# Input projection from tile 5 on as three products of split operands

**Trace summary.** The page is one execution under the profiler, slowest core; times in us unless marked ns, Lnnn a source line. Parts: engine busy times, 40 slices in busy tenths (PEclk is TensorE's granted clock), DMA queues, the critical chain, the costliest instruction groups (busy, mean ns, idle before and its releaser), DMA issues.

```text
span 628.8 us, 10725 instructions; the slowest of 8 cores (613.3 to 628.8 us)
## 1 busy us (share of the span) xinstructions
PE 602.9 (96%) x3520; PEld 370.2 (59%) x3520; DVE 476.1 (76%) x739; ACT 345.7 (55%) x845; POOL 405.3 (64%) x377
## 2 busy tenths in 40 slices
PE   6997899999999999999999999999999999999996
PEld 5873556565575666556565666656565665454543
DVE  2778685775768878696868878696868878999874
ACT  1454748366383756738493756738494756352301
POOL 2718586938559585867859585767859586646200
PEclk9866778888899999999999999999999999999999
DMA  8812331131211313122121312123121312222201
GB/s 216 299 46 83 111 96 37 61 123 34 75 43 61 126 51 101 35 75 98 55 77 61 125 51 90 46 73 101 59 73 60 110 49 72 66 82 80 88 4 50
DMA packets 32551, 50.99 MB, mean 81 GB/s; under 512 B 9440, under 2 KB 11104, under 8 KB 32496
## 3 DMA queue, kind: packets, MB, share of 16 engines
q1 hardware_dynamic: 32496, 50.31, 25.4%
HBM read 20.91 MB, written 4.19 MB: 40 GB/s over the span
## 4 chain that ended last, share of the span: by engine, by line
PE 73%; DVE 7%; ACT 7%; issue 6%; POOL 4%; DMA 1%; SPq 0%; DVEq 0%; ACTq 0%; POOLq 0%
PE py L605 16%; PE wb L475 13%; PE wb L645 13%; PE wb L546 10%; PE px L590 7%; DVE st L1388 5%; POOL dx L1158 3%; PE py L619 2%; PE wb L519 2%; ACT cf L948 2%; ACT xn L864 2%; PE px L502 2%; PE wb L575 1%; PE py L502 1%; PE wb L527 1%
## 5 line engine op out<-in xcount | busy, mean ns | idle before, releaser
L1388 DVE CUSTOM_DVE_ANT_0 st<-px,st,lim 128x1024 f32<-128x1024 f32 x254 | 329.5, 1338 | 79.4 <-PE px L590 78.9
L605 PE MATMUL py<-st,lhc 128*32 128x512 f32 x1024 | 129.1, 623 | 3.1 <-issue 2.4
L475 PE MATMUL wb<-xt,win 128*128 128x256 f32 x416 | 106.6, 407 | 0.0
L1084 POOL TENSOR_TENSOR tap<-tap,later 128x512 f32<-128x512 f32 x78 | 94.1, 1206 | 4.1
L475 PEld LDWEIGHTS wb<-xt,win 128*128 128x128 f32 x416 | 80.0, 200 | 18.3 <-issue 8.1
L590 PE MATMUL px<-stack,cf 32*128 32x512 f32 x512 | 78.4, 507 | 6.4 <-DVE st L1388 5.5
L948 ACT ACTIVATE cf<-wb 64x512 fp32r<-64x512 f32 x64 | 38.0, 593 | 48.6 <-PE wb L575 47.5
L590 PEld LDWEIGHTS px<-stack,cf 32*128 32x128 f32 x512 | 31.4, 186 | 56.4 <-issue 35.8
L826 ACT ACTIVATE later<-wb,early_consts 128x256 f32<-128x256 f32 x156 | 64.2, 508 | 0.0
L605 PEld LDWEIGHTS py<-st,lhc 128*32 128x32 f32 x1024 | 27.6, 111 | 60.6 <-issue 59.6
L546 PE MATMUL wb<-wg_hi,xg_hi 128*128 128x512 f32 x128 | 57.4, 449 | 2.4 <-ACT xn L905 1.4
(11 more groups left out here) (173 smaller groups left out, 1016.3 us busy)
## 6 DMA issues: line engine op xcount, KB each, us to landing
stack<-xhi SPq DMA_DIRECT2D x256, 64.0 KB, 1.9
stack<-xn SPq DMA_DIRECT2D x224, 32.0 KB, 1.8
res<-in_xtok SPq DMA_DIRECT2D x16, 256.0 KB, 3.0
out<-res SPq DMA_DIRECT2D x16, 256.0 KB, 2.3
xt<-in_xT SPq DMA_DIRECT2D x7, 512.0 KB, 4.3
sg<-in_xgate SPq DMA_DIRECT2D x13, 256.0 KB, 2.9
st<-in_w_gate SPq DMA_DIRECT2D x4, 512.0 KB, 13.0
win<-in_w_in SPq DMA_DIRECT2D x3, 512.0 KB, 9.2
```

What stands on the lines that cost most here:

```text
L475: mm = nc.tensor.matmul(wb[bank][:, part * CH:(part + 1) * CH], win[:, q, kd, part * P:(part + 1) * P], xt[f % 2][:, kd, :], start=(kd == ...
L605: mm = nc.tensor.matmul(py[sg_ * QROWS:(sg_ + 1) * QROWS, h * HALF:(h + 1) * HALF], lhc[T % 2][:, sg_, u, :], state(u, s, g)[:, h * HALF:( ...
L1084: nc.gpsimd.tensor_tensor(acc, acc, later[q % 2][tap - 1][:, :, :, 0:n].rearrange("p k n x -> p (k n) x"), ALU.add)\
L1388: nc.vector._custom_dve(ADD_SAT, out=state(u, s, g), in0=px[g][:], in1=before, s0=lim[T % 2][:, 0, col:col + 1], s1=lim[T % 2][:, 1, col:c ...
```

**Timings so far.**

| | before |
|---|---|
| time, median of 2 runs | 631.3 us |
| profiled execution, its own time | 630.54 us |
| its span (slowest core, core 5) | 628.8 us |
| spans of the other cores | 613.3 to 628.5 us |
| busy TensorE / VectorE / ScalarE / GpSimd | 602.9 / 476.1 / 345.7 / 405.3 us |
| records of input_blocks (line 475) | 416 matmuls, busy 106.6 us |
| DMA | 50.99 MB, mean 81 GB/s |
| TensorE's share of the chain that ended last | 73% |

**Task.**

```python
xr, gate = jnp.split(x @ W_in.T, 2, axis=-1)          # the input projection is the half xr
xr = xr + t_emb[:, None, :]
xc = silu(causal_conv4(xr, W_conv) + b_conv)
xn = layernorm(xc) * ln_g + ln_b
Bm, Cm, dt = jnp.split(xn @ W_xproj.T, 3, axis=-1)
dt = jnp.tanh(dt @ W_dt.T + b_dt) * 0.01
Ad = 1.0 + dt * -jnp.tanh(A_log)
Bd = Bm * jnp.minimum(norm(xn), 1.0)
# over the steps: h = clip(h * ad + bd * x_t, -10, 10); y_t = C_t . h
y = ys + D * xn
return x + y * silu(gate) @ W_out.T
```

**Change tried.** Chunks 4 to 7 (tiles 5 to 12) take the input projection as three fp32r products of 256 columns, high x high, high x low and low x high, in place of one fp32 product. The high and low parts of the weights are made in tiles 1 to 4, one quarter in each, in the buffers of the split gated rows (`yt_hi` on ScalarE, `yt_lo` on GpSimd), and stored to a buffer in HBM. From tile 5 on two quarters' parts lie where `win` lay (the `ring`, two slots of 1 MB), and each slot is loaded again after its quarter is used. A chunk of x is loaded into `xt[0]`; ScalarE writes its high part where `xt[1]` lay, GpSimd the remainder over `xt[0]`. So a chunk can be loaded only when the one before has been used up. In even tiles GpSimd's `add_residual` moves behind the second `convolve`, and `low_chunk` comes last. The new semaphores and the drawing of the HBM buffer are left out here.

```diff
+SPLIT = 4
+FIRST_SPLIT_TILE = TPC * SPLIT - 3
+def last_part(T, slot):
+    f, q = chunk_part(T - 1)
+    return f, q + slot
 # buffers
-        win = sb("win", [P, KI // 2, KD, CH])
+        win, ring = in_place_of("ring", "win", [P, KI // 2, KD, CH])
-        xt = [sb(f"xt{b}", [P, KD, CH]) for b in range(2)]
+        (xt[0] and chunk_lo share their place, xt[1] and chunk_hi theirs)
 # the queue (SyncE)
-                    sp.wait_ge(*filled("xr", f - 2, 3))
-                sp.dma_start(xt[f % 2][:], xT[f]).then_inc(xt_loaded[f % 2], 16)
+                    sp.wait_ge(*filled("xr", f - 2 if f <= SPLIT else f - 1, 3))
+                b = f % 2 if f < SPLIT else 0
+                sp.dma_start(xt[b][:], xT[f]).then_inc(xt_loaded[b], 16)
+            def store_parts(q):
+                for part, (source, ready) in enumerate(((yt_hi, win_high), (yt_lo, win_low))):
+                    sp.wait_ge(ready, q + 1)
+                    sp.dma_start(win_parts[:, q, part]..., source[:]...).then_inc(parts_stored, 16)
+            def load_ring(T, slot):
+                f, q = chunk_part(T)
+                q += slot
+                if T == FIRST_SPLIT_TILE:
+                    sp.wait_ge(*filled("xr", SPLIT - 1, 2 * slot + 1))
+                    sp.wait_ge(win_low, 2 * slot + 2)
+                    sp.wait_ge(parts_stored, 32 * (slot + 1))
+                else:
+                    sp.wait_ge(*filled("xr", *last_part(T, slot)))
+                for part in range(2):
+                    sp.dma_start(ring[:, 2 * slot + part]..., win_parts[:, q, part]...).then_inc(ring_loaded[slot], 16)
                 ...
+                if T == FIRST_SPLIT_TILE:
+                    load_ring(T, 1)
+                if FIRST_SPLIT_TILE <= U < QUIET:
+                    load_ring(U, 0)
                 if T > 0 and T % TPC == 0 and T // TPC + 2 < CHUNKS:
                     load_chunk(T // TPC + 2)
                 if U < TILES:
                     stack_first(U)
                 ...
+                if 1 <= T <= KI // 2:
+                    store_parts(T - 1)
+                if FIRST_SPLIT_TILE < U < QUIET:
+                    load_ring(U, 1)
                 if V >= 0:
                     store(V)
 # TensorE, input_blocks(f, q, part)
+                    if f >= SPLIT:
+                        pe.wait_ge(ring_loaded[q % 2], 32 * (2 * (f - SPLIT) + q // 2 + 1))
+                if f >= SPLIT:
+                    high, low = (ring[:, 2 * (q % 2) + i, :, part * P:(part + 1) * P] for i in range(2))
+                    for kd in range(KD):
+                        for w, x in ((high, chunk_hi), (high, chunk_lo), (low, chunk_hi)):
+                            mm = nc.tensor.matmul(wb[bank][:, part * CH:(part + 1) * CH], w[:, kd, :], x[:, kd, :], ...)
-                for kd in range(KD):
+                for kd in range(KD if f < SPLIT else 0):
 # ScalarE
             def copy_yg(h, V):
                 act.wait_ge(yg_turned, 2 * V + h + 1)
+                if 1 <= V <= KI // 2 and h == 0:
+                    act.wait_ge(parts_stored, 32 * V)
+            def high_win(q):
+                act.wait_ge(*filled("ou", q))
+                wait_above_zero(act, parts_stored, 32 * q)
+                nc.scalar.activation(yt_hi[:]..., win[:, q]..., ACT.Copy).then_inc(win_high, 1)
+            def high_chunk(f):
+                act.wait_ge(xt_loaded[0], 16 * (f - SPLIT + 3))
+                nc.scalar.activation(chunk_hi[:], xt[0][:], ACT.Copy).then_inc(chunk_high, 1)
                 ...
                 scale_taps(q + 1, f)
+                if T % 2 == 0 and SPLIT <= T // 2 + 2 < CHUNKS:
+                    high_chunk(T // 2 + 2)
                 copy_out(V)
                 silu_gate(0, T)
+                if T <= KI // 2:
+                    high_win(T - 1)
                 high_coefs(U)
 # GpSimd
+            def low_win(q):
+                pool.wait_ge(win_high, q + 1)
+                nc.gpsimd.tensor_tensor(yt_lo[:]..., win[:, q]..., yt_hi[:]..., ALU.subtract).then_inc(win_low, 1)
+            def low_chunk(f):
+                pool.wait_ge(chunk_high, f - SPLIT + 1)
+                nc.gpsimd.tensor_tensor(chunk_lo[:], xt[0][:], chunk_hi[:]..., ALU.subtract).then_inc(chunk_low, 1)
                 ...
                 low_part(U)
-                add_residual(V)
+                if T % 2 == 1:
+                    add_residual(V)
+                    if T <= KI // 2:
+                        low_win(T - 1)
                 convolve(q + 1, f)
+                if T % 2 == 0:
+                    if T <= KI // 2:
+                        low_win(T - 1)
+                    add_residual(V)
+                    if SPLIT <= T // 2 + 2 < CHUNKS:
+                        low_chunk(T // 2 + 2)
 # VectorE, low_yg
+                if 1 <= V <= KI // 2 and h == 0:
+                    dve.wait_ge(parts_stored, 32 * V)
```

More of the change, by code:

```diff
@@ L85, in bank_use, with build @@
     raise KeyError(key)
-def build(nc, xT, xgate, xtok, first_consts, w_in, w_gate, consts, g_rows, b_rows, d_rows, w_x3, w_dt, w_out, out):
+def build(nc, xT, xgate, xtok, first_consts, w_in, w_gate, consts, g_rows, b_rows, d_rows, w_x3, w_dt, w_out, win_parts, out):
     with ExitStack() as ctx:
@@ L101, in pieces, with in_place_of @@
             return views
+        def in_place_of(name, raw_name, shape):
+            with nc.sbuf_tensor(raw_name, shape, F32) as raw:
+                pass
+            return raw, sb(name, shape, F32R)
         def psum(name, shape):
@@ L128, in build @@
         wdt = sb("wdt", [DS, DS])
-        xt = [sb(f"xt{b}", [P, KD, CH]) for b in range(2)]
+        xt, chunk_parts = [], []
+        for b, part in enumerate(("low", "high")):
+            raw, split = in_place_of(f"chunk_{part}", f"xt{b}", [P, KD, CH])
+            xt.append(raw)
+            chunk_parts.append(split)
+        chunk_lo, chunk_hi = chunk_parts
         xg_hi = sb("xg_hi", [P, KD, P], F32R)
@@ L281, in build @@
         res_loaded = sem("res_loaded")
+        win_high = sem("win_high")
+        win_low = sem("win_low")
+        parts_stored = sem("parts_stored")
+        ring_loaded = [sem(f"ring_loaded{slot}") for slot in range(2)]
+        chunk_high = sem("chunk_high")
+        chunk_low = sem("chunk_low")
         stored = sem("stored")
@@ L339, in load_chunk @@
                 elif f > 2:
-                    sp.wait_ge(*filled("xr", f - 2, 3))
-                sp.dma_start(xt[f % 2][:], xT[f]).then_inc(xt_loaded[f % 2], 16)
+                    sp.wait_ge(*filled("xr", f - 2 if f <= SPLIT else f - 1, 3))
[4 more added lines that the diff above has]
+                    sp.wait_ge(ready, q + 1)
+                    sp.dma_start(win_parts[:, q, part].bitcast(F32), source[:].bitcast(F32).rearrange("p k x -> p (k x)")).then_inc(parts_stored, 16)
+            def load_ring(T, slot):
[8 more added lines that the diff above has]
+                for part in range(2):
+                    sp.dma_start(ring[:, 2 * slot + part].bitcast(F32).rearrange("p k x -> p (k x)"), win_parts[:, q, part].bitcast(F32))\
+                        .then_inc(ring_loaded[slot], 16)
             def load_gate(T):
@@ L346, in load_gate @@
                 else:
-                    sp.wait_ge(*filled("xr", 6, 3))
+                    sp.wait_ge(*filled("xr", CHUNKS - 1, 3))
                     if T >= QUIET + 2:
@@ L471, in input_blocks @@
                     wait_above_zero(pe, *vacant("xr", f, q))
-                    if q in (0, 2):
+                    if q == 0 and f >= SPLIT:
+                        pe.wait_ge(chunk_low, f - SPLIT + 1)
+                    elif q in (0, 2) and f < SPLIT:
                         pe.wait_ge(xt_loaded[f % 2], 16 * (f // 2 + 1))
-                for kd in range(KD):
+                    if f >= SPLIT:
[4 more added lines that the diff above has]
+                        for w, x in ((high, chunk_hi), (high, chunk_lo), (low, chunk_hi)):
+                            mm = nc.tensor.matmul(wb[bank][:, part * CH:(part + 1) * CH], w[:, kd, :], x[:, kd, :],
+                                                  start=(kd == 0 and w is high and x is chunk_hi), stop=(kd == KD - 1 and w is low))
+                for kd in range(KD if f < SPLIT else 0):
                     mm = nc.tensor.matmul(wb[bank][:, part * CH:(part + 1) * CH], win[:, q, kd, part * P:(part + 1) * P],
@@ L951, in copy_coefs @@
                 act.sem_inc(bank_free[bank], 1)
+            def high_win(q):
+                act.wait_ge(*filled("ou", q))
+                wait_above_zero(act, parts_stored, 32 * q)
+                nc.scalar.activation(yt_hi[:].rearrange("p k x -> p (k x)"), win[:, q].rearrange("p k x -> p (k x)"), ACT.Copy).then_inc(win_high, 1)
+            def high_chunk(f):
+                act.wait_ge(xt_loaded[0], 16 * (f - SPLIT + 3))
+                nc.scalar.activation(chunk_hi[:], xt[0][:], ACT.Copy).then_inc(chunk_high, 1)
             def high_wo(i):
@@ L1158, in apply_gate @@
```

(10 more changed lines are left out.)

**Outcome.** Change in run time: +0.47%.

The changed kernel takes 634.19 us (median of 29 runs), the kernel before 631.42 us (26 runs): the ratio is 1.0047, with an interval of 1.0028 to 1.0066. It is slower by half a per cent, and the forecast 625.0 us, with its range up to 631.0 us, missed it. In each kernel's profiled execution six cores ran at a lower granted clock up to tile 3 (mean over the span 0.94, tiles 1 to 4 in 152 to 153 us) and two did not (0.98 to 0.99, 142 to 143 us), so what follows compares the lengths of tiles from tile 4 on, where the kernel before is alike on all cores.

A forecast was written before the change was run, and what follows sets the result against it. The prediction took TensorE to bound the kernel where the change acts: 631.3 us less 7.8 us over eight tiles, plus 1.5 us for new tasks, gives 625 us; range 619.5 to 631.0.

The forecast's parts named there:

- An fp32 product costs 0.456 us; three products of 256 columns 0.375 us.: TensorE's input projection: one fp32r product of 256 columns estimated at 0.125 us, so replacing one fp32 product gains 0.08 us.
- A quarter gains 0.65 us: Input projection on TensorE: 16 quarters gain at most 10.4 us; with 0.32 us mostly hidden, about 0.97 us a tile remains.
- ScalarE must wait for the chunk's late load: Even tiles: ScalarE's copy should end about 373.20, when it takes the output bank; GpSimd's 2.4 us remainder fits in 5.42 us.
- Weight splits in tiles 1 to 4 fall mostly in idle time.: Tiles 1 to 4: splitting the weights was expected to cost little, within the 1.5 us allowed for all new tasks.
- I allow 1.5 us for all this: Allowance of 1.5 us for GpSimd's remainder, ScalarE's copy with its late load, and the weight splits, set against the gain.
- The strongest way to the other side: Weight switches hold each TensorE product at 0.16 us or more, or late chunks hold ScalarE 2 us: 634 us, no gain.

**Why the prediction was wrong.**

The forecast was 625.0 us; the kernel takes 634.19 us, a ratio of 1.0047 (1.0028 to 1.0066) where about 0.990 was forecast.

The main cause that the kernel got slower and not faster is the first load of the second half of the new weight buffer, for tile 5. In the queue's one list it stands behind the stores of the split weights and of the output rows, the stacking of the last rows, the next residual and the gate rows. On the slowest core it was issued at 252.32 us and landed at 260.36, while TensorE was ready at 257.05. TensorE waited 1.0 to 4.2 us on the eight cores. On seven of them the next block then ran at a mean granted clock of 0.50 to 0.67 and took 4.2 to 5.4 us; on the core that waited least it ran at 1.00 and took 3.0. Tile 5 grew from 35.7 us to as much as 42.0 us. With that load alone issued earlier, right behind the store of the output rows, the ratio fell to 0.9977 (0.9957 to 0.9997), which is 4.4 us of 631 less. In a second pair on one chip, with the output rows stored ahead of the weight loads in both, the same move took 620.83 us to 616.51.

That load is about half of the miss. The products alone gave 6.4 us in place of the 7.8 us forecast. The kernel lost 2.8 us all the same, so the new tasks and transfers cost 9.2 us, where 1.5 us was allowed. Of this cost 4.4 us is that one load; what makes up the other 4.8 us the runs did not settle.

- *An fp32 product costs 0.456 us; three products of 256 columns 0.375 us.* Right in direction, and slightly too cautious: three cost 0.35 us.
- *A quarter gains 0.65 us, of which the first half of one quarter is hidden behind GpSimd; 0.97 us a tile, 7.8 us in eight tiles.* The order of size held. The expansions around the second quarter moved from 4.09 to 3.44 us apart. With the products alone in the kernel before, each tile got 0.8 us shorter and the kernel took 0.9899 of its time, 6.4 us less. The term was about a fifth too large.
- *ScalarE must wait for the chunk's late load, GpSimd's remainder of a chunk (its low part, a 128x1024 subtraction) fits in its 5.42 us of idle time.* On the slowest core ScalarE waited 0.3 and 0.5 us for two of the chunks and not at all for the one of tile 8; on the others each wait was 0.2 to 1.3 us, and once 2.9 us. The remainder fits in GpSimd's time but not in VectorE's: on six cores it held one of VectorE's limits (a tensor_scalar of 16 columns, which sets the clip bounds) for 2.20 to 2.25 us in place of 0.17 us, and tile 7 took 35.9 to 36.0 us; on the slowest core the limit came 0.03 us ahead of the remainder, was not held, and tile 7 took 34.8 us. The Trainium skill ("SBUF — State Buffer", Who interferes with whom) says that VectorE and GpSimd share a port pair which one instruction holds to its end, with a tensor_scalar among those that can take it; the trace agrees, as the limit ends with the remainder.
- *Weight splits in tiles 1 to 4 fall mostly in idle time.* The tiles bear it out: on cores with the same clock tiles 1 to 4 together are as long as before within 0.5 us. But the splits' stores stand in the queue ahead of the load that came late.
- *"I allow 1.5 us for all this": the price of the new tasks and transfers.* This is the step that failed; it measured 9.2 us. The allowance counted the engines' tasks, and one late chunk load, and put the first load of the new weight buffer at nothing. It did not follow the queue's list through the tile in which the new buffer is filled for the first time. The loss in tile 5 alone was 3.8 us in the median core and 6.3 us in the worst, and the metric takes the slowest of eight: before, the eight tiles 5 to 12 took 283.4 to 283.5 us on every core, after, 278.6 to 285.9 us (median 283.6), as loads landed earlier or later on each. The 2.4 us between the worst core after and the cores before are nearly the 2.8 us between the two medians.
- *The strongest way to the other side: three times as many weight switches, at 0.16 us a product, or a chunk that holds ScalarE for 2 us in each even tile; then 634 us.* The time is right by luck. A product cost 0.117 us, the weight loads rose from 256 to 384, by half and not threefold, and the chunk held ScalarE that long in one tile of one core.

What stays open is what lies between the kernel with the earlier load (0.9977) and the products alone (0.9899), some 5 us. In the profiled executions tiles 5 to 12 take 278.2 to 281.2 us with the earlier load and 276.9 to 277.1 us with the products alone. Most of that is again tile 5, 34.9 to 39.4 us against 34.8, and on its longest core the gate rows landed 2.60 us late; tiles 6 to 12 add 0.9 us in the median. VectorE's held limit is hardly in it: with the earlier load tile 7 takes 34.7 to 34.8 us on every core, and only one core has one such limit, at the end of tile 8. That late gate rows are the cause there is read from that one core's timeline and was not tested. Leaving out the later weight loads, or the later chunks' tasks, gave medians of 0.9961 and 0.9964 without intervals, so the rest was not divided between them. Storing the output rows ahead of the weight loads brought nothing (1.0059, 1.0040 to 1.0078).

**What to carry to other kernels.**

When a change makes a resident operand into one that is streamed, walk the queue's list through the first tile that uses it, where stores, first loads and the usual loads meet, and compare the landing time with the moment at which the consumer is ready. Price such a wait with the slow clock behind it, and on the slowest core: landing times scatter, so the slowest of eight cores can lose where the median core does not (2.4 us and 0.1 us here over tiles 5 to 12). A task that fits in the idle time of GpSimd can still stop VectorE; look at what VectorE does in that moment. And when a run leaves something out, compare its tiles with those of the kernel it was built on: here a clash came back that the kernel with the earlier load did not have.

**What the runs showed of the hardware.**

- Two records of an fp32 product of 256 columns take 0.456 us from start to start; one fp32r product of 256 columns takes 0.117 us, of 512 columns 0.233 to 0.235 us. Three fp32r products of 256 columns cost 0.77 of one fp32 product, and a switch of weights per product was no limit at 0.117 us.
- An idle wait of 3.44 us on core 0 was followed by 5.4 us at a granted clock of 0.50. Core 1 waited 3.73 us in the same tile and its first record behind the wait had the length of full speed (0.36 us against 0.55 us), but the clock fell just after, to 0.54 over 3.0 us, and the block took 4.5 us. Similar waits do not always cost the same: behind 2.49 us (core 7 of the changed kernel) the block took 4.2 us at 0.67, behind 2.36 us (core 7 of the kernel with the output rows stored first) 3.0 us at 1.00.
- A limit of 16 columns on VectorE took 2.20 to 2.38 us when it began 0.09 to 0.22 us behind the start of a GpSimd remainder of 128x1024, and 0.16 to 0.17 us when it began just ahead of it; within 0.05 us of the start both happened (0.16 to 0.17 us, and twice 2.40 and 2.43 us). In the kernel with the products alone one limit took 0.84 to 0.94 us at the end of tiles 5, 7, 9 and 11, where the kernel before had none over 0.3 us from tile 5 on.
